# A four-layer chain in one kernel: rows of x read in place, first products moved ahead, and the last feed-forward stage written out as a stream

## The chip, the cores and the metric

The kernel runs on one core of a Trainium2 chip, as one launch. The metric is device time in microseconds. TensorE (PE in the rows) does the matrix products, VectorE (DVE), ScalarE (ACT) and GpSimd (POOL) the elementwise work, SyncE (SP) mostly issues DMAs.

## The reference, cut to what matters

The input x is 16 sequences of 256 tokens with 128 features, f32. Four pairs of attention and feed-forward follow each other, each as x = layernorm(x + f(x)):

```python
# layer 0: causal attention, 16 heads of 8, relative positions clipped to -2..2
scores = (einsum(Q, K) + einsum(Q, rel_k)) / sqrt(8)          # then causal softmax
out = einsum(attn, V) + einsum(attn, rel_v)                    # then @ W_o
# layer 0 ffn: 4 experts of 512, the best 2 weighted by softmax
h = silu(x @ w1[e]) * (x @ w3[e]);  out = sum_e gates[e] * (h @ w2[e])
# layer 1: attention in a band of 64; ffn of 8 experts of 256, top 2
# layer 2: Hilbert-ordered block attention; butterfly ffn (folded to plain matrices)
# layer 3 attention: soft hashing of keys into 8 tables of 16 corners
# layer 3 ffn, ternary weights w (entries -1, 0, 1) with scales s:
h = silu(x @ w1 * s1) * (x @ w2 * s2)                          # 128 -> 512
h = gelu(h @ h1 * sh1);  h = gelu(h @ h2 * sh2)                # 512 -> 512, twice
out = h @ w3 * s3                                              # 512 -> 128
```

## The kernel before, in words

x stays in SBUF in two layouts through the whole run: `x_tok` has tokens on the partitions, `x_feat` has features on them. The 4096 tokens are worked in 8 groups of 512 (four tiles of 128; two sequences). The work is one setup and eight phases in a row, each a block of its own with a barrier between: a0 and a1 (`flow_attention`, L622, once "rel" and once "band"), m0 and m1 (`moe`, from L280), the Hilbert attention and the butterfly ffn, a3 (`lsh_attention`, L1297) and f3 (`ternary_ffn`, L1939). Between phases SP issues loads of the next wide weights (`load_wide`, L2857 to L2865).

Every engine has its own instruction stream, and the order in them is written by hand: in the attention phases a list of sections (n, step) says at which step of which sequence each piece stands, with tables of which PSUM bank an entry takes and which entry had it before. Engines wait on each other through counting semaphores alone.

- Setup (L223 to L277): SP loads all of x in one DMA (L236) and then all small parameters (L238), and waits for the last of them. PE turns x tile by tile into `x_feat`. A block of its own for POOL makes `head_of` after it (L582 to L596).
- The attention phases a0, a1 and a3 do not read x where it lies. SP copies each group's columns of `x_feat` into `xg` and its tiles of `x_tok` into `xr` (L753, L758; L1417, L1422). The norm writes `xn`, PE turns it (L1037), ACT copies the turned bank to `xnf` (L1117) and issues two DMAs that bring `xn` and `xnf` back (L1118, L1120). At the end of a phase ACT waits for these stores.
- The start of a0 and a1: PE first spreads bias rows over the partitions (L866) and waits until DVE has copied them (`a_vb`, L1166) and POOL has made its masks; then comes the first projection (L900, L901), from it DVE makes `a_kf` (L1174), POOL the four key tiles `a_kz` (L803 in a0, L805 in a1), and after all four PE begins the scores (L928, L946).
- f32 products in the feed-forward phases are split in a high and a low part, three matmuls each (hi·hi, hi·lo, lo·hi). In `moe` DVE makes the low parts of the weights (L551) after comparing and ranking the router's scores.
- a3 starts with the keys and values (`kv`, L1533), then the hashes (L1522). A unit of hash logits (L1551) goes into one pair of PSUM banks, DVE takes the maximum (L1849), lowers the logits in place of it into `a_corner` (L1852), ACT exponentiates, DVE sums and inverts (L1859, L1861). The next unit's logits wait until this one's are lowered.
- f3 is a hardware loop over pairs of groups (`for_groups`, L71), with `Frame` (L112) for loads, norm, turn and stores and `Chain` (L89) for DVE's own order. One group on PE is: up (24 matmuls), down of the group before (32 small ones), first deep layer (48), second deep layer (48), turn. `down` has one bank, each deep layer waits until all four low parts of its input are there, and f3's output goes out of `xn` by a DMA that ACT issues (L203).

## Time and profile before

| | us |
|---|---|
| median of three runs | 2494.13 (2493.63 to 2498.78) |
| the profiled execution's own time | 2498.91 |
| its span in the trace | 2497.2 |
| PE busy | 2093.1 (84% of the span) |
| PE weight loads | 1659.9 (66%) |
| DVE busy | 1431.1 (57%) |
| ACT busy | 817.1 (33%) |
| POOL busy | 730.0 (29%) |

The page names 56.98 MB moved by DMA in the whole run, a mean of 23 GB/s. How to read what follows: a row of the timeline has the start, the length of the (joined) instructions, the engine, the line, what is written from what, and in brackets how long the engine had been idle before and what ended that. A row of windows has the busy time of each engine in a stretch, then PE's granted clock as a share of full speed. The engines overlap, so the length of a stretch follows from the one that the others wait for, not from a sum.

### The profile page before, as it was taken

The page shows a single profiled execution, that of the slowest core. Times are in us where ns is not written, and L with a number is a line of the kernel's source. Part 1 is how long each engine was busy: PE and PEld are TensorE (multiplying, and loading weights), DVE is VectorE, ACT ScalarE, POOL GpSimd, SP SyncE. Part 2 cuts the span into 40 slices and gives each one's busy share as a digit, 9 for nine tenths or more (in the row PEclk, how much of TensorE's full clock was granted, in tenths as well). Part 3 has the DMA queues.
Part 4 walks back from the last instruction along what each step waited for, and adds up shares of the span by engine and source line. Part 5 has one row for each costly group of instructions (what it writes and reads, how often), then busy time and mean ns, then how long its engine had stood idle before and what let it go on. Part 6 is the DMA issues. An engine that isn't in the chain of part 4 may idle for free. (4 is left out here: it accounts for less than half of the span.)

```text
span 2497.2 us, 50402 instructions
## 1 busy us (share of the span) xinstructions
PE 2093.1 (84%) x20550; PEld 1659.9 (66%) x20550; DVE 1431.1 (57%) x3461; ACT 817.1 (33%) x1312; POOL 730.0 (29%) x939
## 2 busy tenths in 40 slices
PE   3888888699995999987999979887887877588887
PEld 2566656588884677766888857565665665367666
DVE  3655564455553445546777747457899997333333
ACT  0333333322221333332222212232344443344343
POOL 1434444201111222215565623223444443000000
PEclk7988888899997999997999978795798998699999
DMA  4000000000002000001100010000000000100000
GB/s 133 6 19 19 19 23 23 18 1 1 1 1 72 6 19 36 23 23 68 35 18 35 18 47 1 1 18 5 6 6 23 31 14 18 43 1 26 21 17 21
DMA packets 29994, 56.98 MB, mean 23 GB/s; under 512 B 4800, under 2 KB 10443, under 8 KB 28750
## 3 DMA queue, kind: packets, MB, share of 16 engines
q1 hardware_dynamic: 18638, 39.19, 4.5%
q10 hardware_dynamic: 11136, 14.68, 1.6%
q8 instruction: 159, 2.61, 0.4%
q14 instruction: 61, 0.50, 0.1%
HBM read 22.41 MB, written 2.10 MB: 10 GB/s over the span
## 5 line engine op out<-in xcount | busy, mean ns | idle before, releaser
L1209 DVE TENSOR_REDUCE a_smax<-bank 128x2 f32<-128x320 f32 (+2 forms) x512 | 232.2, 516 | 220.1 <-PE bank L946 220.0
L560 DVE TENSOR_TENSOR m_hid<-m_silu,bank 128x512 f32<-128x512 f32 x256 | 175.6, 687 | 220.3 <-PE bank L393 162.7
L459 ACT ACTIVATE m_silu<-bank 128x512 f32<-128x512 f32 x256 | 153.1, 598 | 444.9 <-PE bank L393 444.9
L402 PEld LDWEIGHTS bank<-wide,m_hid 128*128 128x128 f32 x2048 | 266.2, 191 | 20.9 <-DVE m_hid L560 2.9
L402 PE MATMUL bank<-wide,m_hid 128*128 128x128 f32 x2048 | 271.8, 276 | 2.0 <-DVE m_hid L560 2.0
L1098 ACT ACTIVATE a_prob<-bank 128x768 f32<-128x768 f32 (+1 forms) x256 | 179.8, 754 | 269.1 <-PE bank L981 269.0
L391 PE MATMUL bank<-m_x_hi,m_w_hi 128*128 128x512 f32 x512 | 223.7, 437 | 8.7 <-DVE m_w_lo L551 8.7
L392 PE MATMUL bank<-m_x_lo,m_w_hi 128*128 128x512 f32 x512 | 202.4, 395 | 0.0
L393 PE MATMUL bank<-m_x_hi,m_w_lo 128*128 128x512 f32 x512 | 201.7, 394 | 0.0
L1448 POOL TENSOR_TENSOR a_corner<-a_corner,a_csum 128x1024 f32<-128x1024 f32 x64 | 123.6, 1932 | 249.0 <-DVE a_csum L1861 249.0
L975 PE MATMUL bank<-a_qf,a_kz 32*128 32x160 f32 (+2 forms) x2048 | 134.3, 352 | 33.3 <-DVE a_smax L1209 25.9
L348 POOL TENSOR_TENSOR m_lexp<-m_base_e,m_lsub 128x16 f32<-128x16 f32 (+1 forms) x16 | 67.3, 4208 | 222.9 <-DVE m_lsub L483 222.9
L975 PEld LDWEIGHTS bank<-a_qf,a_kz 32*128 32x128 f32 x2048 | 88.1, 194 | 57.6 <-issue 48.6
L928 PE MATMUL bank<-a_masks,identb 128*128 128x160 bf16 x1024 | 106.1, 235 | 21.9 <-ACT a_prob L1098 9.6
L946 PE MATMUL bank<-a_kz,a_qf 32*128 32x160 f32 (+2 forms) x2048 | 123.7, 359 | 0.0
L831 POOL TENSOR_SCALAR_AFFINE_SELECT a_prob<-a_prob 128x260 f32<-128x260 f32 x128 | 55.6, 434 | 199.8 <-ACT a_prob L1098 199.8
L1000 PE MATMUL bank<-a_prob,a_vpad 128*32 128x160 f32 (+2 forms) x2048 | 111.3, 338 | 1.5 <-POOL a_prob L833 1.5
L391 PEld LDWEIGHTS bank<-m_x_hi,m_w_hi 128*128 128x128 f32 x512 | 98.4, 192 | 20.7 <-DVE m_w_lo L551 8.8
L393 PEld LDWEIGHTS bank<-m_x_hi,m_w_lo 128*128 128x128 f32 x512 | 97.2, 190 | 21.3
L1551 PE MATMUL bank<-a_protos_bd,a_hashed 32*128 32x128 f32 x1024 | 86.9, 316 | 27.8 <-DVE a_corner L1852 27.1
L1551 PEld LDWEIGHTS bank<-a_protos_bd,a_hashed 32*128 32x128 f32 x1024 | 73.2, 215 | 51.5 <-DVE a_corner L1852 35.6
L928 PEld LDWEIGHTS bank<-a_masks,identb 128*128 128x128 bf16 x1024 | 70.1, 98 | 55.2 <-issue 22.0
(400 smaller groups left out, 4448.7 us busy)
## 6 DMA issues: line engine op xcount, KB each, us to landing
xg<-x_feat SPq DMA_DIRECT2D x32, 256.0 KB, 2.4
xr<-x_tok SPq DMA_DIRECT2D x32, 256.0 KB, 2.3
wide<-in_m_w SPq DMA_DIRECT2D x6, 1024.0 KB, 6.9
x_tok<-xn ACTq DMA_DIRECT2D x24, 256.0 KB, 2.3
x_feat<-xnf ACTq DMA_DIRECT2D x24, 256.0 KB, 2.4
fold_wst<-in_f_up SPq DMA_DIRECT2D x9, 512.0 KB, 3.9
fold_wst<-in_f_down SPq DMA_DIRECT2D x9, 512.0 KB, 4.8
wide<-in_f_h SPq DMA_DIRECT2D x2, 1024.0 KB, 8.2
```

Of the source, the lines that this page charges most:

```text
L391: pe.matmul(to, hi, x_hi[:, u], start=True, stop=False)
L392: pe.matmul(to, hi, x_lo[:, u], start=False, stop=False)
L393: pe.matmul(to, lo, x_hi[:, u], start=False, stop=True).then_inc((up1_done, up3_done)[which], 1)
L402: last = pe.matmul(bank[:, DOWN + nth % 2, t * P:(t + 1) * P], hid[:, k % 2, t * P:(t + 1) * P], w2[:, f, :], start=(f % FT == 0 and t == ...
L459: act.activation(silu[:, k % 2, :], bank[:, UP1 + k % 2, :], ACT.Silu).then_inc(silu_done, 1)
L560: dve.tensor_tensor(hid[:, k % 2, :], silu[:, k % 2, :], bank[:, UP3 + k % 2, :], ALU.mult).then_inc(hid_done, 1)
L928: pe.matmul(bank[:, b, c + m0:c + m0 + mask.shape[1]], core.identb[:], mask, start=(r == 0), stop=False, skip_group_check=True)
L946: last = pe.matmul(bank[:, b, c:c + width], qf[row:row + 32, g % 2, s * SEQ + tile * P:s * SEQ + (tile + 1) * P], kz[row:row + 32, g % 2, ...
L975: pe.matmul(bank[:, b, c:c + width], kz[row:row + 32, g % 2, h % 4, s * SEQ + tile * P:s * SEQ + (tile + 1) * P], qf[row:row + 32, g % 2, ...
L1098: act.activation(prob[:, place_of(n, pair), :, 0:nk], bank[:, b:b + 2, 0:nk], ACT.Exp).then_inc(expd, 1)
L1209: last = dve.tensor_reduce(smax[:, s, qt, h:h + 5:4], bank[:, b:b + 2, c:c + keys], AX_X, ALU.max)
L1551: last = pe.matmul(bank[:, U_BANK + k, c * P:(c + 1) * P], hashed[32 * e:32 * e + 32, seq % 2, c, t * P:(t + 1) * P], protos_bd[32 * e:32 ...
```

## The change

Six parts, all in the order and the place of work; the arithmetic is the same.

1. Setup: x comes in four DMAs of eight tiles, PE starts turning when the first is there. Parameters are divided in those of layer 0's attention, for which setup waits, and the rest, for which SP waits in a0. POOL makes `head_of` inside setup.
2. Rows and features in place: `x_feat` becomes a view of `x_pad`, which has 8 columns of zeros ahead. The attention phases read group g there; the norm writes `x_tok`, ACT copies the turned bank straight into `x_feat` once the projection and the values of the groups that still need the old columns are through. No DMA of x is left within the phases a0, a1 and a3.
3. Start of a0 and a1: PE projects group 0 before the bias rows; DVE makes `a_kf` before the copy of the bias; POOL makes group 0's key tiles before PE waits for its masks, in the order 0, 2, 1, 3, and the first scores of a group wait for two of the four.
4. `moe`: the low parts of the first weight chunk are made before the ranking, the rest behind it.
5. a3: group 0's hashes come before its keys and values, and the first 12 units alternate between two bank pairs, so that a unit's logits wait for the unit two before.
6. f3 is unrolled and reordered: up of the next group stands between the two deep layers of this one, `down` has two banks, each deep layer's first output takes its input parts one by one, SP stores the output from `x_tok`, nothing is turned, and h1's and h2's parts are made after the first stage's weights.

The core of the diff:

```diff
-                sp.dma_start(core.x_tok[:], D["x"].rearrange("(t p) d -> p t d", p=P)).then_inc(x_in, 16)
-                for tile, name in params:
+                for c in range(groups // 2):
+                    tiles = slice(2 * c * TILES, 2 * (c + 1) * TILES)
+                    sp.dma_start(core.x_tok[:, tiles, :], rows[:, tiles, :]).then_inc(x_in[c], 16)
+                for tile, name in early:
+                    sp.dma_start(tile, D[name]).then_inc(first_in, 16)
+                for tile, name in late:
                     sp.dma_start(tile, D[name]).then_inc(core.params_in, 16)
-
-                sp.wait_ge(core.params_in, 16 * len(params))
+                sp.wait_ge(first_in, 16 * len(early))
...
# moe, DVE
+                weight_lows(0)
+                dve.wait_ge(mask_made, 2)
+                compare(0)
+                rank_experts(0)
+                for c in range(1, 4):
+                    weight_lows(c)
...
# flow_attention, POOL
-                    for a in range(4):
+                    for a in (0, 2, 1, 3):
...
-                    last.then_inc(kz_made, 1)
+                        last.then_inc(kz_made, 1)
# flow_attention, PE
                     if quad == 0 and s == 0:
                         pe.wait_ge(q_out, g + 1)
-                        pe.wait_ge(kz_made, g + 1)
+                        pe.wait_ge(kz_made, 4 * g + 2)
+                    if quad == 1 and s == 0:
+                        pe.wait_ge(kz_made, 4 * g + 4)
...
# flow_attention, ACT
-                    act.copy(core.xnf[:, g % 2, :], bank[:, first_bank(("turn", g, 0)), :]).then_inc(frame.turned_out, 1)
-                    act.dma_start(core.x_tok[:, g * TILES:(g + 1) * TILES, :], core.xn[:, g % 2]).then_inc(x_stored[g % 2], 16)
-                    act.wait_ge(frame.turned_out, g + 1)
-                    act.dma_start(core.x_feat[:, g * GT:(g + 1) * GT], core.xnf[:, g % 2, :]).then_inc(x_stored[g % 2], 16)
+                    act.wait_ge(projected, g + 1)
+                    act.wait_ge(valued, min(g + 2, groups))
+                    act.copy(feat(g), bank[:, first_bank(("turn", g, 0)), :]).then_inc(turned_out, 1)
# lsh_attention
+    FILL = 12
+    unit_bank = lambda unit: 2 if unit < FILL and unit % 2 else U_BANK
...
-                    if unit:
+                    if unit >= FILL:
                         pe.wait_ge(lowered, unit)
+                    elif unit >= 2:
+                        pe.wait_ge(lowered, unit - 1)
# ternary_ffn, PE, after
+                up(0)
+                pe.wait_ge(w_lo_made, 3)
+                pe.wait_ge(out_scale_made, 1)
+                for g in range(groups):
+                    deep_layer(g, 0)
+                    if g:
+                        down(g - 1)
+                    if g + 1 < groups:
+                        up(g + 1)
+                    if g == 0:
+                        pe.wait_ge(w_lo_made, 4)
+                    deep_layer(g, 1)
+                down(groups - 1)
# ternary_ffn, ACT, after
+                for g in range(groups):
+                    first_gelus(g)
+                    if g + 1 < groups:
+                        silus(g + 1)
+                    if g + 2 < groups:
+                        split(g + 2)
+                    last_gelus(g)
# ternary_ffn, DVE, after
+                for g in range(groups):
+                    deep_lows(g)
+                    if g + 1 < groups:
+                        products(g + 1)
+                    if g:
+                        residual(g - 1)
+                    if g + 2 < groups:
+                        split(g + 2)
+                    if g:
+                        norm(g - 1)
```

How this moves instructions, at three places. First DVE at the start of a0, before the change (`a_vb` is the copy of the spread bias, `a_kf` the keys of the first projection, `a_prod` products with relative keys):

```order
L1158 TENSOR_REDUCE a_lane<-ident 128x32
L1159 CAST a_spread<-a_lane 128x512
L1160 MEMSET a_vpad 128x3072
L1163 MEMSET a_vpad 128x8x2 x8
L1164 MEMSET a_mneg 128x256
L1166 COPY a_vb<-bank 128x512
L1174 TENSOR_SCALAR a_kf<-bank,w_l_bk 128x512
```

The same engine and place after it:

```order
L991 TENSOR_REDUCE a_lane<-ident 128x32
L992 CAST a_spread<-a_lane 128x512
L993 MEMSET a_vpad 128x3072
L996 MEMSET a_vpad 128x8x2 x8
L997 MEMSET a_mneg 128x256
L1003 TENSOR_SCALAR a_kf<-bank,w_l_bk 128x512
L1106 COPY a_vb<-bank 128x512
```

The keys now stand ahead of the bias copy; the setup of constants ahead of both keeps its order.

Second, PE at the start of a3, before (`a_wkp` is the key weight times the hash planes, `a_protos_bd` the corners):

```order
L1485 MATMUL bank<-a_planes_bd,w_l_wk 128x512
L1486 MATMUL bank<-w_l_bo,ones_row 128x128
L1488 MATMUL bank<-a_wkp,a_mneg 128x512
L1533 MATMUL bank<-w_l_wkv,xg 128x256 x4
L1522 MATMUL bank<-xg,a_wkp 128x256 x4
L1551 MATMUL bank<-a_protos_bd,a_hashed 128x128 x24
```

And after:

```order
L1297 MATMUL bank<-a_planes_bd,w_l_wk 128x512
L1298 MATMUL bank<-w_l_bo,ones_row 128x128
L1332 MATMUL bank<-x_pad,a_wkp 128x256 x4
L1491 MATMUL bank<-a_wkp,a_mneg 128x512
L1342 MATMUL bank<-w_l_wkv,x_pad 128x256 x4
L1362 MATMUL bank<-a_protos_bd,a_hashed 128x128 x24
```

The hashes moved ahead of the keys and values and of the clearing product; the units behind them keep their place.

Third, DVE in f3 from the first group's last products on, before (`f_hid` is the product of silu and second branch, `f_hid_parts`, `f_deep_parts` and `f_x_parts` are low parts):

```order
L2093 TENSOR_TENSOR f_hid_parts<-f_hid,f_hid_parts 128x512 x2
L2099 TENSOR_TENSOR f_deep_parts<-f_gelu,f_deep_parts 128x512 x4
L2115 TENSOR_TENSOR f_x_parts<-xg,f_x_parts 128x512
L2124 SCALAR_TENSOR_TENSOR f_hid<-bank,w_f_w2s,f_silu 128x512 x2
L2093 TENSOR_TENSOR f_hid_parts<-f_hid,f_hid_parts 128x512
```

After:

```order
L1936 TENSOR_TENSOR f_hid_parts<-f_hid,f_hid_parts 128x512 x2
L1932 TENSOR_TENSOR f_h_parts<-wide,f_h_parts 128x2048
L1927 TENSOR_TENSOR f_x_parts<-x_pad,f_x_parts 128x512
L1955 TENSOR_TENSOR f_deep_parts<-f_gelu,f_deep_parts 128x512 x4
L1945 SCALAR_TENSOR_TENSOR f_hid<-bank,w_f_w2s,f_silu 128x512 x2
L1936 TENSOR_TENSOR f_hid_parts<-f_hid,f_hid_parts 128x512
```

The next group's x is divided before this group's first deep layer is done, and its products follow directly on that layer's low parts. On PE the matching change is this, before (end of up, then down of the group before, then the first deep layer):

```order
L1988 MATMUL bank<-f_x_parts,f_w_parts 128x512
L1992 ISA
L1994 REGISTER_ALU
L1997 MATMUL bank<-wide,f_deep 128x128 x16
L2016 REGISTER_ALU
L2020 ISA
L1986 MATMUL bank<-f_hid_parts,f_h_parts 128x512
```

and after (end of the first deep layer, down of the group before, up of the next group):

```order
L1806 MATMUL bank<-f_hid_parts,f_h_parts 128x512
L1807 MATMUL bank<-f_hid_parts,f_h_parts 128x512
L1808 MATMUL bank<-f_hid_parts,f_h_parts 128x512
L1839 MATMUL bank<-wide,f_deep 128x128 x16
L1806 MATMUL bank<-f_x_parts,f_w_parts 128x512
L1807 MATMUL bank<-f_x_parts,f_w_parts 128x512
```

## Rows read from the trace of the kernel before

**Rows 1.** The page: busy time, share of the span and instructions of each engine.
```profile
PE 2093.1 (84%) x20550; PEld 1659.9 (66%) x20550; DVE 1431.1 (57%) x3461; ACT 817.1 (33%) x1312; POOL 730.0 (29%) x939
```

**Rows 2.** Windows: from:to, length, busy PE PEld DVE ACT POOL, PEclk, DMA share, GB/s.
```profile
28.00:458.00 430.00, 342.64 (x4642) 244.23 (x4642) 227.63 (x613) 131.18 (x216) 178.44 (x380) 0.86 0.08 27
229.70:243.40 13.70, 12.80 (x122) 8.59 (x125) 3.90 (x8) 2.78 (x6) 4.11 (x9) 0.50 0.01 2
462.00:778.00 316.00, 305.57 (x1890) 271.80 (x1890) 169.07 (x521) 90.01 (x153) 33.56 (x27) 0.98 0.00 1
1693.14:1754.80 61.66, 48.02 (x373) 36.37 (x377) 49.13 (x52) 18.11 (x23) 22.05 (x15) 0.56 0.01 5
2374.00:2411.50 37.50, 31.69 (x152) 25.86 (x152) 12.61 (x27) 16.07 (x23) 1.20 (x2) 1.00 0.06 21
```

**Rows 3.** Timeline, border of setup and a0: start, length, engine, line, [idle before <-releaser].
```profile
26.12 0.11 POOL L591 MEMSET head_of<- 128x16 f32 x1 [24.24 <-ACTq L588]
27.50 1.28 SPq L2865 DMA_DIRECT2D wide<-in_m_w  x3
29.17 0.58 SPq L753 DMA_DIRECT2D xg<-x_feat  x1
```

**Rows 4.** Timeline, the start of a0 on DVE, PE and POOL.
```profile
34.71 0.27 DVE L1164 MEMSET a_mneg<- 128x256 f32 x1
...
39.27 2.04 PE L900 MATMUL bank<-xg,a_wqs 128*128 128x512 f32 x2 [5.97 <-DMA xg<-x_feat]
...
44.12 4.05 POOL L803 TENSOR_SCALAR a_kz<-a_kf,w_l_relk,a_member 128x512 f32<-128x512 f32 x4 [13.84 <-DVE a_kf L1174]
...
48.32 1.02 PE L928 MATMUL bank<-a_mask_q,identb 128*128 128x128 bf16 x8 [5.30 <-POOL a_kz L803]
```

**Rows 5.** One line, L803 in a0: duration ns min/median/max.
```profile
L803 POOL TENSOR_SCALAR a_kz<-a_kf,w_l_relk,a_member x32: 757/767/1804, 44.1 to 360.6; 128x512 f32<-128x512 f32 x32
```

**Rows 6.** One line, PE's L918 in a0: idle until, us in total, times.
```profile
  ACT a_attt L1111: 8.8, 6
```

**Rows 7.** Timeline, ends of a0 and of the butterfly stage, and m0's start.
```profile
457.76 0.58 ACT L1117 COPY xnf<-bank 128x512 f32<-128x512 f32 x1 [7.96 <-PE bank L1037]
...
462.59 0.56 PE L416 MATMUL bank<-w_m_rb,ones_row 1*128 1x4 f32 x2 [4.86 <-PEq L65]
...
468.73 0.79 PE L391 MATMUL bank<-m_x_hi,m_w_hi 128*128 128x512 f32 x1 [3.78 <-DVE m_w_lo L551]
...
1676.48 1.28 ACT L1785 ACT_TABLE_LOAD   x1 [0.79 <-PEq L65]
```

**Rows 8.** Timeline, the start of a1.
```profile
780.56 0.50 SPq L753 DMA_DIRECT2D xg<-x_feat  x1
...
785.70 0.27 DVE L1164 MEMSET a_mneg<- 128x256 f32 x1
...
795.91 6.18 POOL L805 TENSOR_SCALAR a_kz<-a_kf,a_member 128x512 f32<-128x512 f32 x4 [9.77 <-DVE a_kf L1174]
...
802.24 1.23 PE L928 MATMUL bank<-a_masks,identb 128*128 128x160 bf16 x8 [7.41 <-POOL a_kz L805]
```

**Rows 9.** Waits, 1690 to 1760: us in total, times, longest.
```profile
DVE a_cmax L1849 <- PE bank L1551: 15.5, 11, 4.0
```

**Rows 10.** Timeline, f3: its start, a table load in group 5, the last down's reader.
```profile
2177.84 1.29 DVE L2088 TENSOR_TENSOR f_w_parts<-wide,f_w_parts 128x512 fp32r<-128x512 f32 x2
...
2184.90 0.77 PE L1986 MATMUL bank<-f_x_parts,f_w_parts 128*128 128x512 f32 x1 [7.42 <-DVE f_x_parts L2115]
...
2375.07 1.28 ACT L2049 ACT_TABLE_LOAD   x1 [1.93 <-PE bank L1988]
...
2488.72 0.69 DVE L2106 TENSOR_TENSOR acc<-bank,f_out_scale 128x512 f32<-128x512 f32 x1 [10.62 <-PE bank L1997]
```

**Rows 11.** Waits, 2374 to 2411.5: us in total, times, longest.
```profile
PE bank L1986 <- DVE f_x_parts L2115: 2.3, 1, 2.3
PE bank L1986 <- DVE f_deep_parts L2099: 2.2, 1, 2.2
```

More of the change, by code:

```diff
@@ L232, in setup @@
         half = core.sem(ctx, "setup_half")
+        early = [p for p in params if p[1].startswith("l0_")]
+        late = [p for p in params if not p[1].startswith("l0_")]
+        core.params_count = 16 * len(late)
         with nc.Block() as block:
@@ L1141, in _ @@
                         near_exps(n - 1)
-                for u in range(2):
-                    act.wait_ge(x_stored[u], 32 * (groups // 2))
             @block.vector
@@ L2127, in body @@
                         if f:
[L2128 to L2139 removed]
+                            hid_part(g, f - 1)
```

641 lines of the change are left out of this document (247 added, 394 removed).

## The prediction, made before the result was known

> **What bounds the kernel now.** I read the page first, then windows by stage, then the timeline at every stage's border, and last the waits. The page says that PE is busy 84% of the span [rows 1]; the reader is to see that an average hides two kinds of stage. In m0 PE is busy 305.57 of 316.00 us at a granted clock of 0.98: nothing is to be had there but at its edges. In a0 it is busy 342.64 of 430.00 at 0.86, with a stretch of 13.70 us in which it is busy 12.80 and yet at 0.50, the lower of its two levels (1.2 of 2.4 GHz). In the ternary stage one group's period, from the start of one "up" to the next, is 37.50 with 31.69 busy at 1.00: 5.81 us of PE idle per group, at full clock [rows 2]. The rest of the loss stands at the borders, where PE waits for loads and preparations [rows 3, 4, 7, 8]. So PE sets the end nearly everywhere, and each part is priced by how much PE idle it removes and what ends that idle next.
>
> The sum goes by the profiled execution's own 2498.91 us. The median of the runs shown is 4.78 lower, so the forecast is the median less the same sum.
>
> **Setup.** POOL starts `head_of` at 26.12, 0.65 us of work at most with its steps, the wide load is issued at 27.50, a0 opens at 29.17 [rows 3]. After the change the separate block goes: 27.50 - 26.12 = 1.4 us. The landing of the late parameters no longer ends setup either; no row shows that wait alone, it lies between 0 and the rest of the gap, and I take 0.7. SP still issues every parameter, and three DMAs more, before it leaves. Together **2.1**, bounds 0 and 3.5.
>
> **Start of a0.** The stage opens at T = 29.17; PE's first score product is at 48.32, T + 19.15 [rows 3, 4]. The chain: PE's projection waits 5.97 for the DMA of `xg` until 39.27, its two products of 2.04 end at about 43.2, POOL starts the key tiles at 44.12 and needs 4.05 for four [rows 4]. After: the projection reads in place and starts at once, ending near T + 4.3. DVE has then still its constants before it, which now end at 34.98 = T + 5.8 [rows 4]; this is late next. Then `a_kf`, 0.9 by 43.2 to 44.12: T + 6.7. Two key tiles cost 1.5 by the median of 0.767 and 2.6 with one at the longest of 1.804 [rows 5]; I take 2.5, since the tiles again run beside DVE's products. Scores at T + 9.3: **9.8** saved, bounds 8 (four tiles as slow as now, or the masks late) and 11.5 (the constants overlapped better). One long tile is thus a row's fact: four take 4.05, where four medians would be 3.07. The Trainium skill (SBUF — State Buffer, "Who interferes with whom") has a rule for it: a VectorE instruction with two inputs in SBUF and a GpSimd one that reads SBUF contend for a shared port, and one of them blocks for the whole other. By it both tiles could be hit, 2 x 1.04 instead of 1, and the saving would be 8.8.
>
> **a0 in its steady part.** PE waits six times, 8.8 us in all, for `a_attt`, a copy that ACT makes behind `xnf` and the issue of a store [rows 6]. A DMA issue costs 0.58 on SP [rows 3]. With the stores gone each wait shrinks by about that and its semaphore: 6 x 0.67 = **4.0**, bounds 0 (another input is late) and 8.8.
>
> **Ends of a0, a1, a3.** The last `xnf` copy ends at 458.34 and m0's first product is at 462.59, 4.25 later: the store's landing and the barrier. Where a stage already writes in place, the next one starts 0.79 after the copy [rows 7]. So 3.4 for a0; for the other two I take a little less each, as their successor issues its own first work before PE's, 2.8 and 2.9. **9.1**, bounds 6 and 10.2.
>
> **m0 and m1 start.** PE waited 3.78 for the first low part of the weights [rows 7]. That wait goes, but DVE's own list has the same length, and PE is stopped again a few products later by what DVE then owes. **1.5** for both, bounds 0 and 7.6.
>
> **Start of a1.** T = 780.56; first scores at 802.24, T + 21.7. DVE's constants end at 785.97, T + 5.4; then a_kf 0.8, and two of four tiles, 6.18 / 2 = 3.1 [rows 8]: T + 9.5. **12.2**, bounds 10 and 13.5. The load of `xg` had stood behind the wide loads; it exists no more.
>
> **a3.** Hashes before keys and values take one wait for PE off the way to the first unit. DVE's longest wait for logits is 4.0 [rows 9]; I take 1.2 of it, bounds 0 and 4. In the units after it DVE waits 15.5 - 4.0 = 11.5 us for PE [rows 9], since a unit's logits wait for the lowering of the last. With two bank pairs they run beside it. But the stretch of 61.66 us has 49.13 of DVE and 48.02 of PE in it, PE at a clock of 0.56 [rows 2]; neither can go under some 50. I take **7**, bounds 0 and 11.5. With the first part 8.2.
>
> **f3.** Start: PE's first "up" is at 2184.90, after an idle of 7.42 that began 0.8 into the stage. It waits for the parts of all four weights and then of x. DVE has those of the first two at 2179.13 [rows 10]; with x's own part ahead of them, "up" can start near 2179.8. 5.1 saved. Steady: 5.81 idle per group stands before the first x part (2.3), the second deep layer (2.2) and inside "up", where the silu waits behind a table load of 1.28 that comes only when the first "up" product is there [rows 2, 10, 11]. After, x is divided a group ahead, each deep layer follows on other work, and the table load stands behind the gelus with "down" to cover it. What remains is 31.69 less the turn's four products, some 0.5 by estimate: 31.2. Before, eight periods of 37.5 and one last down, 3.8 (2488.72 less its start), are 303.8; after, 8 x 31.2 = 249.6 with all downs in it. 54.2 saved. Against it: the first group begins at the low clock (its first product takes 0.77 [rows 10], and a busy stretch after a start loses some 4 so, an estimate), and h1's parts hold DVE's first products, 1. The tail of 8.5 from 2488.72 on stays, since the output was stored by one DMA per group already. 5.1 + 54.2 - 5 = **54**, bounds 46 (the table load still seen, 8 x 1.28, less some of that) and 60.
>
> **Sum.** 2.1 + 9.8 + 4.0 + 9.1 + 1.5 + 12.2 + 8.2 + 54 = 100.9. On the profiled execution 2398.0, on the median 2494.13 - 100.9 = **2393**. Its own range, most bounds not falling together: 2380 to 2406.
>
> **Rivals.**
>
> *The clock comes back (B).* Behind the wait for `a_attt` PE does 13.70 us at 0.50, busy 12.80 [rows 2], once per group in six groups. If the shorter wait no longer brings the low level, or for a shorter while, each stretch gives back up to half of 12.8; the weight loads (8.59 of it) don't all halve, so about 4.7: 6 x 4.7 = 28, time **2365**. For it: the stretch starts right at the wait, and nothing else is idle there. Against it: 0.8 of the 1.47 us of mean wait stay by my own term, and the waits before it in the group stay too. The Trainium skill (TensorE: Matmul & The Clock Gate, "What's actually happening") puts it as "the default state is throttled, and activity releases the throttle". By that, shorter waits can only help; the trace agrees so far, as the level falls behind idle time.
>
> *Little at the starts (C).* SP's issues still hold setup (-2.1), the fill of a3 is PE's at the low clock (-5), and the table load of f3 stays exposed because ACT reaches it only as "up" ends (up to 8 x 1.28 = 10.2). Sum 17 less, and a bit of B against it: **2408**. For it: PE's 48.02 in the fill is nearly DVE's 49.13 [rows 2]. Against: ACT has 16.07 busy in 37.50 in f3 and should be early.
>
> *No gain.* The idle is given back in each stage to the next limit; or the change does not do what it says (waits in place of DMAs hold ACT's copy until the values of the next group, and so the turn's bank). Then within 5 us of 2494. Against: two starts and f3's 5.8 per group have no other engine near.
>
> *Slower.* f3 as a stream is dense, but each product still waits on semaphores. If PE is granted only the low level there, a group's 31.2 at 1.00 costs up to as much again; with the weight loads beside it some 28: 8 x 28 = 224, time 2393 + 224 = about **2617**. It decides when 101 / 224 = 45% of the stage runs at the low level. Against it: m0 has the same form of products at 97% busy and is granted 0.98 [rows 2].
>
> **How the numbers follow.** Forecast 52%, B 20%, C 22%, no gain 3%, slower 3%. The likeliest is 2393. The range takes in B's and C's middles and half of what lies beyond: 2360 to 2418. A measurement of this kernel can tell some 0.2%, 5 us, from no change. Faster by more than that 95%, within it 2%, slower 3%.
>
> **What would show it.** First scores at T + 9.3 in a0 and at T + 9.5 in a1; no DMA of x from SP or ACT between setup and f3's output; 0.8 us from the last turned copy to the next stage. In a0, PE's wait for `a_attt` under 0.9 each, and the clock behind it at 0.50 for me, above it for B. In a3's fill a unit near 4.2 us. In f3 a first "up" at T + 3, groups of 31.2 us, and the table load of silu ending before "up" does its first product; a group over 33 would make that step wrong, and with it half of the sum. A time over 2418 or under 2360 makes the whole wrong.

## The result and the profile after

The changed kernel takes 2376.47 us (median of four runs, 2375.37 to 2381.36) where the kernel before takes 2496.45 (four runs): a ratio of 0.9521 with a 95% interval of 0.9498 to 0.9543. The forecast was 2393 in a range of 2360 to 2418, so the time is inside, 16.5 us under the forecast: the gain is 120 us where 100.9 was forecast. The profiled run took 2375.37 with a span of 2373.6, which is 123.6 less than the 2497.2 before; the sum had said 100.9.

The head of the page of the kernel after: span, busy time by engine, and the granted clock in 40 slices.

```profile
span 2373.6 us, 50075 instructions
...
PE 2061.2 (87%) x20550; PEld 1642.7 (69%) x20550; DVE 1429.3 (60%) x3461; ACT 815.3 (34%) x1312; POOL 730.0 (31%) x939
...
PEclk7999989899998999997999988887799998879999
```

The busy times of DVE and POOL are those of [rows 1] within 2 us: no work went away there. PE is 32 us less busy with the same 20550 products; what differs for it is the granted clock. The rest of the gain is idle time.

Five of the stages as windows of the kernel before (from:to, length, busy PE PEld DVE ACT POOL, granted clock, DMA share, GB/s), in the order a0, m0, a1, a3, f3:

```profile
29.20:462.50 433.30, 342.64 (x4642) 244.23 (x4642) 227.63 (x613) 131.53 (x216) 178.42 (x380) 0.86 0.08 28
462.50:780.50 318.00, 305.57 (x1890) 271.80 (x1890) 169.07 (x521) 90.05 (x153) 33.56 (x27) 0.98 0.01 1
780.60:1139.70 359.10, 311.95 (x4962) 231.31 (x4962) 171.62 (x514) 116.58 (x209) 77.17 (x90) 0.94 0.09 34
...
1676.50:2176.70 500.20, 382.22 (x4902) 285.46 (x4903) 400.43 (x593) 192.38 (x267) 180.99 (x155) 0.82 0.05 18
2176.70:2497.20 320.50, 260.89 (x1218) 212.47 (x1218) 106.97 (x221) 133.17 (x188) 9.64 (x16) 0.96 0.06 20
```

And of the kernel after:

```profile
26.00:426.00 400.00, 325.27 (x4642) 233.52 (x4642) 229.18 (x613) 130.66 (x216) 177.49 (x380) 0.92 0.03 9
427.00:745.00 318.00, 308.90 (x1890) 273.56 (x1890) 169.04 (x521) 90.05 (x153) 33.62 (x27) 0.98 0.00 1
745.60:1089.00 343.40, 311.58 (x4962) 230.84 (x4962) 171.53 (x514) 116.05 (x209) 77.20 (x90) 0.96 0.03 11
...
1625.90:2109.80 483.90, 372.53 (x4902) 278.91 (x4902) 399.31 (x593) 192.18 (x266) 181.04 (x155) 0.84 0.01 2
2109.80:2373.60 263.80, 250.91 (x1218) 210.72 (x1218) 106.52 (x221) 132.55 (x188) 11.42 (x16) 0.98 0.03 9
```

The reader is to see in which column the time went. In f3 PE's busy time falls by 10 us and the length by 57: idle. In a0 the length falls by 32, of which 17 are in PE's busy column, and the clock goes from 0.86 to 0.92. From the first instruction of each stage to that of the next, against the terms of the forecast:

| stage | before | after | saved | forecast |
|---|---|---|---|---|
| setup, to a0's start | 29.17 | 26.29 | 2.9 | 2.1 |
| a0 | 433.4 | 401.0 | 32.4 | 17.2 |
| m0 and m1 | 648.6 | 650.5 | -1.9 | 1.5 |
| a1 | 359.2 | 342.3 | 16.9 | 15.0 |
| Hilbert and butterfly | 206.1 | 205.9 | 0.2 | 0 |
| a3 | 500.2 | 483.9 | 16.3 | 11.1 |
| f3, to the end | 320.5 | 263.8 | 56.8 | 54 |

Of the 22.7 us that were missed, 15.2 are in a0 alone. The starts, on the timeline of the kernel after (PE, a0, then POOL and PE, a1):

```profile
26.62 1.22 PE L728 MATMUL bank<-x_pad,a_wqs 128*128 128x512 f32 x1 [15.07 <-DVE a_bqs L982]
...
35.44 1.02 PE L756 MATMUL bank<-a_mask_q,identb 128*128 128x128 bf16 x8 [3.03 <-POOL a_kz L636]
...
746.70 0.12 POOL L612 MEMSET a_pad_score<- 128x32 f32 x1 [5.54 <-SPq L597]
...
756.09 1.23 PE L756 MATMUL bank<-a_masks,identb 128*128 128x160 bf16 x8 [4.11 <-POOL a_kz L638]
```

First scores stand at T + 9.15 in a0 and T + 9.39 in a1, where [rows 4] and [rows 8] had T + 19.15 and T + 21.7: 10.0 and 12.3 saved. The wait before them is still for `a_kz`, now with two tiles. The end of a0 (ACT, then POOL's first work in m0) answers to [rows 7]:

```profile
425.73 0.59 ACT L954 COPY x_pad<-bank 128x512 f32<-128x512 f32 x1 [7.99 <-PE bank L867]
427.25 0.11 POOL L200 MEMSET m_base_e<- 128x16 f32 x1 [3.95 <-POOLq L63]
```

0.93 from the copy's end to the next stage, where 4.2 stood: 3.3 saved. That leaves 19 of a0's 32.4 for its steady part, where the forecast had 4.0. There PE's wait for `a_attt` shrank as foretold, from 8.8 to 4.7 in six, and the time at the low clock shrank with it, from 13.7 us in each of five groups to 3.4 in one and 6.8 in four. First the line of waits of L746, then a window on one such stretch and the rest of its group, one on a3's fill, and one on a whole group of f3:

```profile
  ACT a_attt L948: 4.7, 6
```

```profile
203.10:209.90 6.80, 6.43 (x64) 4.47 (x65) 3.68 (x11) 1.86 (x4) 1.67 (x4) 0.50 0.01 2
209.90:250.90 41.00, 33.77 (x518) 24.82 (x516) 24.26 (x65) 14.52 (x25) 20.19 (x43) 1.00 0.01 2
1640.80:1691.10 50.30, 40.21 (x389) 30.87 (x385) 47.84 (x51) 17.79 (x23) 21.76 (x15) 0.69 0.00 1
2192.40:2223.20 30.80, 30.80 (x154) 26.11 (x153) 12.50 (x27) 15.99 (x23) 1.56 (x2) 1.00 0.03 9
```

Where the low stretches stand is not the same in the two kernels. The longest stops of PE in a group are one for DVE's `a_smax` and, some ten us on, the one for `a_attt`. Both in one group, first in the kernel before, then in the one after:

```profile
218.55 0.67 PE L975 MATMUL bank<-a_qf,a_kz 32*128 32x256 f32 x5 [1.74 <-DVE a_smax L1209]
...
228.38 1.92 PE L918 MATMUL bank<-head_of,a_prod 128*128 128x16 f32 x14 [1.58 <-ACT a_attt L1111]
```

```profile
201.47 0.67 PE L805 MATMUL bank<-a_qf,a_kz 32*128 32x256 f32 x5 [1.74 <-DVE a_smax L1038]
...
212.93 1.26 PE L746 MATMUL bank<-head_of,a_prod 128*128 128x16 f32 x10 [0.82 <-ACT a_attt L948]
```

Before, the low stretch of 13.70 ([rows 2], from 229.70) opens 1.3 us after the stop for `a_attt`. After, the stretch from 203.10 to 209.90 opens 1.6 us after the stop for `a_smax` and is over before the one for `a_attt` begins. In e3, which has the same code in a0, a group's low time comes in two pieces, one at 202.3 behind the first stop and one at 212.6 behind the second, again 6.8 us in all. So the low time goes down with the wait for `a_attt`, but it does not all stand behind that wait: the stop of 1.74 for `a_smax` is in both kernels, and of the theories below only e10's rival allows for it.

A group of a0 has a period of 47.8 us in place of 51.1. In f3 PE is busy 30.80 of 30.80 at 1.00; [rows 2] had 31.69 of 37.50, with the same 152 products in a group (24, 32 and 96; the window of the kernel after also touches two at its ends). The kernel before turned nothing in f3 either, as `Frame.turn` returns at once where there is an output, and no row of a turn stands in that stage. In a3 the first unit to the thirteenth now take 50.4, before 61.6, at a clock of 0.69 in place of 0.56. On PE and ACT in f3, the first "up" and a table load of silu:

```profile
2112.78 0.79 PE L1806 MATMUL bank<-f_x_parts,f_w_parts 128*128 128x512 f32 x1 [2.14 <-DVE f_w_parts L1932]
...
2255.53 1.28 ACT L1879 ACT_TABLE_LOAD   x1
```

"Up" starts 2.9 after the stage, and the table load ends at 2256.81, before the first silu, which had to wait 1.63 for PE.

### The profile page after: what moved, and what is told of

Same layout as the page of the kernel before. It is cut to its first block and busy times, and to the rows that moved or that the text cites. A ratio compares the mean times of both kernels' runs of the same rounds, so it can differ in the third digit from the quotient of the medians.

```text
span 2373.6 us, 50075 instructions
## 1 busy us (share of the span) xinstructions
PE 2061.2 (87%) x20550; PEld 1642.7 (69%) x20550; DVE 1429.3 (60%) x3461; ACT 815.3 (34%) x1312; POOL 730.0 (31%) x939
## 5 line engine op out<-in xcount | busy, mean ns | idle before, releaser
L265 PE MATMUL bank<-wide,m_hid 128*128 128x128 f32 x2048 | 273.5, 277 | 5.6 <-DVE m_hid L427 5.6
L1261 POOL TENSOR_TENSOR a_corner<-a_corner,a_csum 128x1024 f32<-128x1024 f32 x64 | 123.6, 1932 | 235.3 <-DVE a_csum L1670 235.3
L805 PEld LDWEIGHTS bank<-a_qf,a_kz 32*128 32x128 f32 x2048 | 86.1, 188 | 57.3 <-issue 48.7
L255 PEld LDWEIGHTS bank<-m_x_lo,m_w_hi 128*128 128x128 f32 x512 | 98.9, 193 | 11.9
L1534 ACT ACTIVATE a_corner<-a_corner 128x1024 f32<-128x1024 f32 x64 | 67.7, 1057 | 105.4 <-DVE a_corner L1661 104.6
```

What stands on the lines that cost most here:

```text
L255: pe.matmul(to, hi, x_lo[:, u], start=False, stop=False)
L265: last = pe.matmul(bank[:, DOWN + nth % 2, t * P:(t + 1) * P], hid[:, k % 2, t * P:(t + 1) * P], w2[:, f, :], start=(f % FT == 0 and t == ...
L805: pe.matmul(bank[:, b, c:c + width], kz[row:row + 32, g % 2, h % 4, s * SEQ + tile * P:s * SEQ + (tile + 1) * P], qf[row:row + 32, g % 2, ...
L1261: pool.tensor_tensor(tile, tile, csum[:, unit % 2].unsqueeze(2).to_broadcast([P, 64, 16]), ALU.mult).then_inc(weighted, 1)
```

## The experiments

Lengths of stages are read from each run's trace; a0 means from its first instruction to m0's. Stages that an experiment does not touch differ between runs (m0 317.7 to 319.9, a3 482.8 to 486.5, the Hilbert attention 131.9 to 136.4), so a difference of under some 3 us in a stage is not read as an effect by itself. a0 scatters most: in the changed kernel, e3, e4, e7 and e8, which all have its code, it is 397.1 to 405.8. The stretch from the turn of group 0 to the turn of group 5 is firmer, 229.8 to 231.7 in these and e9.

### Does the length of PE's wait set the clock behind it?

Theory: in a0 PE's stop for `a_attt` is what puts it on the low level, and the longer it is the longer the low stretch. Rival: a wait costs its own length. Six runs change that wait, each by moving or adding a small piece of work on ACT or PE.

**e1.** The changed kernel, ACT made late:

```diff
                     if (n, step) in turn_at:
                         store(turn_at[n, step])
+                        if rel:
+                            act.copy(idle_copy[:], wk[:].unsqueeze(1).to_broadcast([P, TILES, P]))
                     if step == 0 and is_seq(n - 3):
                         att_copy(n - 3)
```

> The changed kernel, with one more copy of 128x512 on ACT in a0, right behind the copy of the turned bank into x_feat and ahead of the copy of a_attt, in each of eight groups: the ACT time of some 0.6 us that the two DMA issues took there before, without any DMA. Theory (the wait is what lowers the clock): PE's six waits for a_attt grow from 0.8 to 1.4 us, the stretch of low clock behind each returns from 6.8 to 13.7 us, the group's period in a0 from 47.8 to about 51, and a0 ends some 18 to 20 us later (about 2395 in all). Rival (only the wait itself counts, and the rest of the gain in a0 came from reading in place or from the order of the key tiles): six times 0.6, 3.6 us later (about 2380).

Measured: 2385.61 us, ratio 0.9567 (0.9543 to 0.9591). The six waits are 7.3 us (1.34 in five of them; the first group's is 0.55 as in every kernel), a0 is 409.0, 8.0 longer. Neither number was right: more than twice the rival's 3.6, less than half of the theory's 18. From group 0 to 5 it is 5.1 to 7.0 longer for 2.6 us more of wait.

**e2.** The changed kernel, ACT in the other order:

```diff
-                    if (n, step) in turn_at:
-                        store(turn_at[n, step])
                     if step == 0 and is_seq(n - 3):
                         att_copy(n - 3)
+                    if (n, step) in turn_at:
+                        store(turn_at[n, step])
```

> The changed kernel, with ACT's copy of a_attt (and then the turned bank) in the other order in the attention of a0 and a1: a_attt first. Theory (the wait is what lowers the clock): the 0.8 us of PE's wait per group shrinks to about 0.2, the low stretch of 6.8 us behind it shrinks or goes; a0's period falls from 47.8 to 45 or 46, 10 to 17 us less in all. Rival (the wait alone): 6 x 0.6, at most 3.6 us less. a1 stays within 1 us by both, since PE waits there for other things.

Measured: 2379.04 us, ratio 0.9541 (0.9523 to 0.9559), not distinguishable from the change as a whole. Waits 3.3, a0 397.5: 3.5 shorter, which is within a0's scatter. From group 0 to 5 it is 227.9, 1.9 to 3.8 shorter for 1.4 us less of wait. a1 342.8, unmoved. By itself the rival's number.

**e5.** The same three lines moved in the kernel before, and nothing else.

> The kernel before, with one thing changed: in its attention phases ACT copies a_attt before it copies the turned bank and issues the two stores, in place of after them. Theory (the length of PE's wait for a_attt sets how long PE runs at the low level after it): the wait of 1.47 us falls to about 0.5, the low stretch of 13.7 us in each group of a0 falls to 6.8 or less, a0's period from 51.1 to about 48, and the whole becomes 15 to 20 us shorter (about 2476). Rival (a wait costs only its own length): 6 us shorter at most. Second rival (reading in place brought a0's gain): nothing.

Measured: 2475.74 us, ratio 0.9920 (0.9894 to 0.9945), 19 us from an edit that moves one copy: under 1% of the kernel, but the interval excludes no change. The waits fall from 8.8 to 3.3, a0 from 433.4 to 412.0, a group from 51.1 to between 46.2 and 47.7. PE's L918 in this run, what it stood idle for:

```profile
  ACT a_attt L1111: 3.3, 6
```

That is the theory's number and far from both rivals: the waits gave back 5.5 us of their own and the stage 21.4. With all its loads and stores of x still there, its groups 0 to 5 take 228.8, as e2 has it without them (227.9) at the same waits; so reading in place as such brought nothing in a0's steady part that these runs can tell; it brought the shorter wait.

**e6.** The changed kernel with the two stores per group again, into scratch:

```diff
                     act.copy(feat(g), bank[:, first_bank(("turn", g, 0)), :]).then_inc(turned_out, 1)
+                    if rel:
+                        act.dma_start(back_tok[:, g % 2], tokens(g)).then_inc(x_stored[g % 2], 16)
+                        act.wait_ge(turned_out, g + 1)
+                        act.dma_start(back_feat[:, g % 2, :], feat(g)).then_inc(x_stored[g % 2], 16)
```

> The changed kernel, where ACT in a0 again issues two DMAs per group behind the copy of the turned bank, of the rows and of the columns, into scratch tiles that nobody reads, and waits for them at the stage's end. Theory: PE's waits for a_attt are 1.4 to 1.5 us again, the low stretch 13.7, a0's period 50.5 to 51.1, and with 3.3 for the landing at the stage's end a0 is 20 to 23 us longer. Rival (the first experiment's 8 us for 0.43 us more of wait is all there is, and the rest of a0's gain came from the loads by SP or the key tiles): 11 to 12 us longer.

Measured: 2392.02 us, ratio 0.9592 (0.9564 to 0.9620). The line of waits:

```profile
PE bank L749 <- ACT a_attt L951: 8.3, 6, 1.6
```

a0 is 414.8, 13.8 longer, some 3.3 of it the landing at the end. Between the two numbers, nearer to the rival's 11 to 12.

**e10.** As e2, and on PE the attention's turn ahead of the turn of the normed rows:

```diff
# PE
-                    if (n, step) in turn_at:
-                        turn(turn_at[n, step])
                     if step == 0 and is_seq(n - 3):
                         turn_att(n - 3)
+                    if (n, step) in turn_at:
+                        turn(turn_at[n, step])
```

> The changed kernel, in a0 and a1 with ACT's copy of a_attt ahead of the copy of the turned bank (as in the second experiment) and on PE the turn of the attention's output ahead of the turn of the normed rows, so that PE has the latter's four products to do while ACT copies a_attt. Theory: the wait of 0.55 us before the near products goes to nearly nothing; if each wait is paid for by low clock behind it, a0's period goes from 47.7 to 45 or 46, 10 us less in all than the second experiment. Rival (under some 0.8 us the length of the wait changes nothing more, since PE's other waits set the low stretches): within 3 us of the second experiment.

Measured: 2373.76 us, ratio 0.9509 (0.9475 to 0.9544). The waits are gone (0.6 in one), and a0 is 394.1, 3.4 under e2 and 6.9 under the changed kernel. From group 0 to 5 it is 222.4 (222.2 in e12, which has the same order), 5.5 under e2 for 2.7 us of waits. The last wait of 0.55 was worth more than itself, yet not 10 us. In total its ratio can't be told from the changed kernel's.

**e11.** As e1, with the copy twice as long.

> As the first experiment, with a copy twice as long (128x1024, some 1.1 us): PE's waits for a_attt become some 1.7 us, longer than the 1.47 before the change. Theory: from 1.47 us on the low stretch is 13.7 us in every group, a0's period 51 or more, a0 20 to 24 us longer than in the changed kernel. Rival (each 0.1 us of wait costs the same, as 1.3 for 0.43 in the first experiment): 6 x 3, 18 us longer, with stretches of mixed length. Second rival (the kernel before had a further cause in its loads, which 1.38 us of wait with stores alone did not bring back: 13.8 us): under 16 us longer.

Measured: 2394.12 us, ratio 0.9597 (0.9562 to 0.9633).

```profile
PE bank L747 <- ACT a_attt L949: 9.4, 6, 1.8
```

a0 is 416.7, 15.8 longer, with waits longer than before the change. The theory in its strong form (a step back to 13.7 in every group from 1.47 on) falls: the trace has low stretches of 6.8 to 13.7 us. The second rival's "under 16" holds by 0.2 us in a0, the first rival's 18 is what the medians of the whole show (17.6), and with a0's scatter the run does not choose between the two.

All of it in one table, from the turn of group 0 to the turn of group 5, which lies inside the steady part:

| kernel | six waits | group 0 to 5 | PE busy in it | clock in it | a0 |
|---|---|---|---|---|---|
| e10 | 0.6 | 222.4 | 188.9 | 0.96 | 394.1 |
| e2 | 3.3 | 227.9 | 192.3 | 0.95 | 397.5 |
| e5 (kernel before) | 3.3 | 228.8 | 193.7 | 0.94 | 412.0 |
| after | 4.7 | 231.2 | 194.6 | 0.93 | 401.0 |
| e1 | 7.3 | 236.8 | 198.3 | 0.91 | 409.0 |
| e6 | 8.3 | 240.6 | 201.2 | 0.90 | 414.8 |
| e11 | 9.4 | 244.2 | 203.8 | 0.89 | 416.7 |
| before | 8.8 | 248.8 | 209.7 | 0.86 | 433.4 |

All but the last lie within 3 us of a line: (244.2 - 222.4) / (9.4 - 0.6) = 2.5 us of stage for 1 us of wait. The same stretch as windows of e10, e11 and the kernel before, in that order:

```profile
163.49:385.90 222.41, 188.92 (x2858) 137.99 (x2857) 133.76 (x363) 80.71 (x133) 105.51 (x228) 0.96 0.01 2
```

```profile
161.32:405.55 244.23, 203.83 (x2858) 147.18 (x2857) 133.14 (x363) 84.37 (x137) 105.87 (x229) 0.89 0.01 2
```

```profile
174.85:423.70 248.85, 209.65 (x2858) 151.03 (x2857) 133.77 (x363) 80.14 (x132) 105.63 (x229) 0.86 0.06 21
```

All three have the same 2858 products in it. From e10 to e11 the stretch grows by 21.8 us. Of this 14.9 are in PE's busy column, at a lower clock, and 6.9 are idle time, less than the 8.8 by which the waits for `a_attt` grow: PE's other idle time together fell, so no other wait is behind it. DVE and POOL have the same busy time in all of them.

The kernel before lies some 6 us above the line (222.4 + 2.5 x 8.2 = 242.9 against 248.8). Its extra is the clock again: 5.8 us more of PE busy than in e11, at 0.86. It goes when the wait goes (e5), but a wait of that length brought no such extra in e6 or e11. Why its five long stretches were all of 13.7 and theirs of mixed length stays open, and so does why the low time stands at one time behind the stop for `a_smax` and at another behind that for `a_attt`.

### m0 and m1

**e3.** The order of compare, rank and low parts put back in `moe`.

```diff
                 split(0)
-                dve.wait_ge(core.ffn_in, core.wide_loads)
-                weight_lows(0)
                 dve.wait_ge(mask_made, 2)
                 compare(0)
                 rank_experts(0)
-                for c in range(1, 4):
+                dve.wait_ge(core.ffn_in, core.wide_loads)
+                for c in range(4):
                     weight_lows(c)
```

> The changed kernel, with the order of the low weight parts in moe put back: compare and rank first, then all eight low parts. The trace of the changed kernel has m0's first expert product 3.4 us earlier but the seventh 0.5 us later than before, and m0's length 1.4 us greater, m1's 0.5. If the order does this, m0 and m1 are 1.5 to 2 us shorter together than in the changed kernel, and m0's last product of a hidden part is 306.7 us after the stage's start. Rival (the clock at the stage's start comes from how the border before it was passed, and the order does nothing): both lengths stay.

Measured: 2379.39 us, ratio 0.9543 (0.9523 to 0.9562). m0 is 319.9 and m1 331.6 (in the changed kernel 319.5 and 331.1), while kernels with the new order had m0 at 317.7 to 319.9. The rival holds: the order does nothing that these runs can tell. My suspicion that it costs 1.5 us was one run's scatter.

### The fill of a3

**e4.** `FILL = 0`, so no alternation.

> The changed kernel with FILL = 0: in a3 all units use one pair of banks and each unit's logits wait for the lowering of the unit before. Theory (the alternation of banks made the fill's gain of 11.3 us between the first unit and the thirteenth, partly since PE with shorter waits is granted the higher clock more): units return to 4.66 us, the thirteenth starts 63.4 or so after the first's place, and a3 is 11 us longer, about 2387.5 in all. Rival (the order of hashes and the start brought part of it): 7 us longer, about 2383.5.

Measured: 2385.77 us, ratio 0.9568 (0.9550 to 0.9586). DVE's waits for logits, 1640 to 1700, in e4 and then in the changed kernel:

```profile
DVE a_cmax L1658 <- PE bank L1362: 8.0, 11, 1.9
```

```profile
DVE a_cmax L1658 <- PE bank L1362: 2.6, 4, 1.3
```

The first unit to the thirteenth take 57.3, with alternation 50.4 (49.2 to 51.2 over the kernels that have it and this order of the hashes): 6.9 from the banks, the rival's 7. a3 is 490.9, 7.0 longer.

**e7.** Keys and values first again in group 0:

```diff
-    kv_at = lambda n, step: group_at(n + 4) if step == (3 if n == -4 else 0) else None
+    kv_at = lambda n, step: group_at(n + 4) if step == 0 else None
```

(with the clearing product back at the head).

> The changed kernel, where a3 starts with the keys and values of group 0 and then its hashes, as before; the alternating banks stay. Without alternation the units from the first to the thirteenth took 57.3 us, with it 50.4, before the change 61.6: 4.3 of the 11.3 are not the banks'. Theory A (the order of hashes and keys moved group 0's work out of the first units' way): first unit 1.8 us later and the thirteenth 4 to 6 later than in the changed kernel. Theory B (the 4.3 come from the loads and stores of x that are gone, which held the second group's hashes): first unit 1.8 later, thirteenth 1.8 later.

Measured: 2376.00 us, ratio 0.9523 (0.9499 to 0.9548). DVE's first unit:

```profile
1640.72 1.23 DVE L1658 TENSOR_REDUCE a_cmax<-bank 128x64 f32<-128x1024 f32 x1 [3.90 <-PE bank L1362]
```

It is 2.85 us later after the stage's start than in the changed kernel, the thirteenth 2.65. But the kernels with a3 as changed fall in two kinds: the first unit at 14.8 to 15.0 after the stage's start (after, e1, e6, e8, e11; e4 too) or at 16.0 to 16.1 (e2, e3, e9, e10, e12), and the thirteenth at 65.1 to 67.4. e7 has 17.68 and 67.85. So keys and values first cost 1.6 to 2.9 at the first unit and 0.5 to 2.8 at the thirteenth. Theory A's 4 to 6 is out, theory B's 1.8 is covered, and no finer reading stands. At the 33rd unit this kernel is 1.3 ahead of the changed one, and a3 as a whole is 482.9 against 483.9. What the hashes first gain at the start is not there at the stage's end; the term of 1.2 is nothing that can be told. The 4.3 of the fill that are neither banks nor hashes (61.6 before, 57.3 in e4) go with the loads and stores of x or with the clock, which was 0.56 before and is 0.70 in e4's fill too, without the alternation; e5, whose a3 is that of before, had 59.6, so some 2 of them are scatter. The rest was not taken apart.

### f3, and the starts

**e8.** The order of before in an otherwise changed f3:

```diff
                 for g in range(groups):
+                    if g:
+                        up(g)
+                        down(g - 1)
                     deep_layer(g, 0)
-                    if g:
-                        down(g - 1)
-                    if g + 1 < groups:
-                        up(g + 1)
                     if g == 0:
                         pe.wait_ge(w_lo_made, 4)
                     deep_layer(g, 1)
```

> The changed kernel, where f3 has the order of before: up of a group, down of the group before, first deep layer, second deep layer (and ACT and DVE in the matching order). It stays unrolled, in place, with x divided a group ahead and the deep layers taking their parts one by one. Theory A (most of the gain came from dividing x early and from waiting part by part, the order only hides the table load and the first product): a group's period is 32 to 32.5 in place of 30.8, the stage 10 to 14 us longer. Theory B (the order is what removed the waits): period 35 or more, the stage over 30 us longer.

Measured: 2388.74 us, ratio 0.9567 (0.9541 to 0.9592), a group's period 32.37, f3 273.5, 9.7 longer. Theory A, with the stage just under its 10 to 14. What PE stands for is one thing, the fifth of the eight parts of "up", which waits for `f_hid`; the silu that `f_hid` needs comes behind the table load:

```profile
2185.81 0.50 PE L1806 MATMUL bank<-f_x_parts,f_w_parts 128*128 128x512 f32 x1 [0.85 <-DVE f_hid L1944]
```

**e9.** Three undone, each in its own stage. f3 has the order of before, and:

```diff
# f3, PE
-                            if o == 0:
-                                pe.wait_ge((hid_lo, deep_lo)[layer], g * F + f + 1)
+                            if o == 0 and f == 0:
+                                pe.wait_ge((hid_lo, deep_lo)[layer], g * F + F)
# a0, a1, PE
-                        pe.wait_ge(kz_made, 4 * g + 2)
+                        pe.wait_ge(kz_made, 4 * g + 4)
# setup: x in one DMA
```

> The changed kernel with three things put back, each in a stage of its own so that the trace tells them apart. Setup: x in one DMA, the split of the parameters kept. SP spends 3.99 us on four issues of x and 1.74 on the next, before it was 0.91 and 5.54, so I expect a0 to open 0.8 us later; the rival (the earlier start of PE's turning brought it) says 2 us or more. a0 and a1: the first scores of a group wait for all four key tiles. Expected: first scores at T + 10.7 in a0 and T + 12.2 in a1, where the changed kernel has them 1.6 and 3.1 earlier; nothing in the later groups. f3: the order of before and also one wait for all four parts at the head of a deep layer. With the order of before alone a group took 32.4; if waiting part by part is worth the 2.2 us that PE stood before the second deep layer, it is now 34.3 to 34.8; if the parts come early enough anyway, 32.4.

Measured: 2417.24 us, ratio 0.9691 (0.9658 to 0.9724). PE's waits in six groups of f3, and its first scores in a0 and a1:

```profile
PE bank L1804 <- DVE f_deep_parts L1952: 13.5, 6, 2.2
PE bank L1804 <- DVE f_hid L1942: 5.1, 6, 0.8
```

```profile
37.27 1.02 PE L754 MATMUL bank<-a_mask_q,identb 128*128 128x128 bf16 x8 [5.28 <-POOL a_kz L634]
...
762.02 1.23 PE L754 MATMUL bank<-a_masks,identb 128*128 128x160 bf16 x8 [7.19 <-POOL a_kz L636]
```

A group takes 34.45. So f3's 6.7 us per group (37.5 to 30.8) are taken apart, in this order of undoing: 1.6 for the order, 2.1 for the parts one by one, and 3.1 (37.5 to 34.45) for all that e9 leaves changed: x divided early, two banks for `down`, no loads of x and no loop. The 2.3 that PE stood for `f_x_parts` ([rows 11]) are gone in e9, so the early division has most of the 3.1; the others were not run apart. a0 opened at 26.63, 0.3 later: setup's four DMAs are worth next to nothing as long as SP's issues end setup. The last copy of turned x does end at 17.62 there and at 12.18 with four DMAs, which would count where a0 opens at 15.19, as in e12. First scores at T + 10.65 and T + 12.46: waiting for two tiles is worth 1.5 and 3.1, as computed.

**e12.** e10 and the late parameters issued in a0:

```diff
# setup
-                for tile, name in late:
-                    sp.dma_start(tile, D[name]).then_inc(core.params_in, 16)
# a0, SP
                 if rel:
+                    for tile, given in core.late:
+                        sp.dma_start(tile, given).then_inc(core.params_in, 16)
                     sp.wait_ge(core.params_in, core.params_count)
```

> The kernel of the tenth experiment (turn of the rows between turn and use of the attention's output), with one thing more: the 26 or so DMAs of the late parameters are issued by SP inside a0, ahead of its wait for them, and no longer in setup. Theory (SP's issues alone hold a0's start: in the changed kernel PE and DVE are done with x at 12.2 us, the last late issue ends at 23.66 and a0 opens at 26.3): a0 opens at 14 to 15 and everything after it 11 to 12 us earlier, about 2362 in all. Rival (the landing of the early parameters or of x comes later when all are queued so closely, or the wide load is then late for the first experts): 5 us or less.

Measured: 2357.96 us (2354.00 to 2368.92, six runs), ratio 0.9455 (0.9431 to 0.9478), five and a half per cent under the kernel before and 0.7 under the changed one. That is 15.8 us less than e10, of which 11.1 are at the border; the stages behind it differ by no more than their scatter. SP and POOL at the border:

```profile
13.49 1.30 SPq L2728 DMA_DIRECT2D wide<-in_m_w  x3
15.19 0.33 SPq L601 DMA_DIRECT2D w_m_r<-in_m_r  x1
15.19 0.12 POOL L607 MEMSET a_start_mask<- 128x32 f32 x1 [13.05 <-POOLq L2720]
```

a0 opens at 15.19, 11.1 earlier, and is 390.2 long. This is the version to keep.

## Why the prediction was right in most steps, and where it was not

In each item the first number is the forecast and the second what the trace shows.

- **Setup, 2.1 for 2.9.** The landing of the late parameters and the extra block went, as its reasons said; they were read from the rows and not undone one by one. The line "SP still issues every parameter" was the real limit, and e12 shows that it was worth 11 us more. I had priced the change and not asked what would then bound.
- **Start of a0, 9.8 for 10.0, and of a1, 12.2 for 12.3.** DVE's constants, `a_kf` and two tiles came as computed, and e9 confirms the price of the two tiles. One of the four tiles of a0 was long again (3.94 for four, 4.05 before). By the Trainium skill (SBUF — State Buffer, "Who interferes with whom") both of the first two could have been hit; with T + 9.15 only one was, the second, with 1.69 us.
- **a0's steady part, 4.0 for 19: the step that failed.** Its working said that each wait shrinks by 0.67 and so saves 0.67. The first half held (8.8 to 4.7 in six). The second did not, as the term put the clock at nothing. From group 0 to 5 the same 2858 products take 17.6 us less, and 15 of them are PE busy time at a higher clock (0.86 to 0.93); in e5 5.5 us of waits took 21.4 us of stage with them. That was rival B, given 20% and 28 us. Its core holds, that a shorter wait brings less time at the low level; its size was too large, and two of its readings were wrong. The stretches of 13.7 stand in five groups and not six, and with them its own sum would be 5 x 4.7 = 23.5. And it took nothing else to be idle there, where the stop of 1.74 for `a_smax` stands ten us ahead, behind which the low stretches of the changed kernel open. The Trainium skill (TensorE: Matmul & The Clock Gate, "What's actually happening") says that activity releases the throttle; the runs agree, from a clock of 0.96 with 0.6 us of the wait to 0.89 with 9.4 us of it.
- **Ends, 9.1 for 8.7.** a0's is 3.4 for 3.3, a1's and a3's 2.8 and 2.9 for 2.7 each; the 0.93 from copy to next stage is close to the 0.79 that stood in the kernel already.
- **m0 and m1, 1.5 for nothing.** First products came 3.4 us earlier, the seventh was at its old place or later. The sentence that DVE's list has the same length was right, and it should have given 0.
- **a3, 8.2 for 13.1 up to the thirteenth unit.** The banks gave 6.9 (e4), forecast 7. The order of the hashes, forecast 1.2, gave nothing by the end (e7). Some 4 came from elsewhere; the bound "neither can go under some 50" held at 50.4. PE's clock in the fill was 0.69, not 0.56, but the alternation did not do that, as e4 without it has 0.70.
- **f3, 54 for 56.8.** Start 5.1 for 5.3 ("up" at 2.9 after the stage opens, 8.2 before), period 31.2 for 30.8. Eight times that difference is the missing 3. The 0.5 taken off 31.69 for "the turn's four products" has no ground: there was no turn in f3 before, though the description of the kernel lists one. The same 152 products take 0.9 less of PE's busy time where no stop breaks them; what makes the 0.9 was not taken apart. So this term came near by luck.
- **The other rivals.** C (little at the starts) did not come: setup gave 2.9 and not 0, the banks of the fill 6.9 and not 2, and the table load is hidden. Neither did "no gain" or "slower"; f3 is granted 0.98.

The total lies in the range with a0's term far too small. The range had been widened to take in the middle of rival B, and without that (its own 2380 to 2406) 2376.47 would have been outside.

## What to carry to other kernels

Where PE stops in every round and the rows of the round show the lower clock, price the stop at more than its length, in this stage 2.5 us for 1, list every other stop of the round before calling one the cause, and look for a copy that another engine could make a step earlier or for four small products that PE could do in between. Where a change removes one limit at a border, compute what the next limit is and what moving it would take: the list of DMA issues on SP was in plain sight and was worth more than most of the edits. When several remedies act on one stage, undo them step by step: the order was worth 1.6, part by part 2.1, and the early division with what else changed 3.1. And run the unchanged stage several times before reading a stage's length: a0 with the same code varied by 8.7 us, a fixed stretch inside it by 1.9.

## What the runs showed of the hardware that was not expected

A delay of ACT by a plain copy and by two DMA issues did the same to PE for the same length of wait (236.8 at 7.3, 240.6 at 8.3, 244.2 at 9.4), so here it was the wait and not the DMA traffic. In a group of the kernel before no stop of PE was longer than 1.74 us, and yet 13.7 us of it were at the low level, with PE busy for 12.80 of them. The same stage of the same code varied between runs by 2 to 9 us (the Hilbert attention from 131.9 to 136.4, a0 from 397.1 to 405.8), more than the effect of several edits.
